# Vision tower of token scoring, recurrent attention and feed-forward: softmax in other batches, the gate by tanh, and the order of every engine written out

### What is the reference?

```python
# x: (16, 1, 1024, 256)
h = tanh(x @ W1 + b1); energy = h @ W2 + b2          # one energy per token
weights = softmax(energy, axis=1)                    # over an axis of length 1
h = (x * weights[..., None]).sum(axis=1)
# recurrence over the 16 steps, 32 blocks of 8x8 state per lane
k, v, q = layernorm(h) @ W_k.T, layernorm(h) @ W_v.T, layernorm(h) @ W_q.T
def step(S, kvq):
    k_norm = k_t / (norm(k_t) + 1e-6)
    retrieved = einsum('bnij,bnj->bni', S, k_norm)
    S_new = tanh(S + einsum('bni,bnj->bnij', v_t - retrieved, k_norm))
    Sq = einsum('bnij,bnj->bni', S_new, q_t)
    return S_new, Sq * silu(Sq)
h = h + recurrence
xg = layernorm(h).reshape(8, -1, 256)                # 8 groups of 2 steps
h = h + (xg @ W1[g].T + b1[g]) @ W2[g].T + b2[g]
```

### Which lines change?

Scoring and the loading of x go in pieces of 2, 2, 4, 4 and 4 steps, no longer 4, 4, 4, 4. Softmax, variances and gains go in batches of steps 0-1, 2-7 and 8-15; all are on ScalarE (exponential) and VectorE, none on GpSimd. Roots are taken in three sessions (steps 0-1, 2-5, 6-15), each with a load of the root table before it and of the other table after it. The gate is written as (1 + tanh(s/2)) times s^2/2, so ScalarE does a square and a tanh, where it did one silu. Every engine's loop over turns is replaced by a list of calls for the whole program, and many waits stand in this list instead of in the functions; folds are cut into pieces of one to eight matmuls. Nine warm-up matmuls at the start become six.

```diff
-BATCHES = [(0, 4), (4, 8), (8, 16)]
-PARTS = [(0, 1), (1, 2), (2, 4), (4, 8), (8, 10), (10, 12), (12, 14), (14, 16)]
-CHUNK = 4
-KEYS = [(0, 1), (1, 2), (2, 4), (4, 6), (6, 8), (8, 10), (10, 12), (12, 14), (14, 16)]
-REHEARSALS = 9
+PIECES = [(0, 2), (2, 4), (4, 8), (8, 12), (12, 16)]
+BATCHES = [(0, 2), (2, 8), (8, 16)]
+SCORED = [1, 3, 5]
+PARTS = [(0, 1), (1, 2), (2, 4), (4, 6), (6, 8), (8, 10), (10, 12), (12, 14), (14, 16)]
+SESSIONS = [(0, 2), (2, 6), (6, 16)]
+KEYS = [(0, 2), (2, 4), (4, 6), (6, 8), (8, 10), (10, 12), (12, 14), (14, 16)]
+REHEARSALS = 6
...
@gpsimd
-            def exponential(b):
-                lo, hi = BATCHES[b]
-                gp.wait_ge(e_ready, hi // CHUNK)
-                tt(shifted[:, lo:hi], energy[:, lo:hi], energy[:, lo:hi], ALU.subtract).then_inc(shifted_ok, 1)
-                gp.wait_ge(shifted_ok, b + 1)
-                tt(expo[:, lo:hi], eul[:, lo:hi], shifted[:, lo:hi], ALU.pow).then_inc(expo_ready, 1)
-            def weights(b):
...
-            def gains(b):
...
-            for n in range(STEPS):
-                if has(n - 1):
-                    query_product(n - 1, 1)
-                if n in WEIGHT_TURNS:
-                    weights(WEIGHT_TURNS[n])
-                if n in GAIN_TURNS:
-                    gains(GAIN_TURNS[n])
-                if has(n + 1):
-                    retrieve(n + 1, 0)
-                if n > 0 and n in EXP_TURNS:
-                    exponential(EXP_TURNS[n])
-                if has(n):
-                    query_product(n, 0)
-                for m in DEVIATIONS.get(n, []):
-                    layer_norm2(m)
-                if n not in (0, 2) and has(n + 2):
-                    unit_key(n + 2)
-                if has(n + 1):
-                    retrieve(n + 1, 1)
...
+            unit_key(1)
+            retrieve(1, 0)
+            retrieve(1, 1)
+            query_product(0, 0)
+            query_product(0, 1)
+            unit_key(2)
+            retrieve(2, 0)
+            retrieve(2, 1)
+            unit_key(3)
+            unit_key(4)
+            unit_key(5)
+            query_product(1, 0)
+            query_product(1, 1)
+            retrieve(3, 0)
...
+            query_product(3, 1)
+            unit_key(10)
+            unit_key(11)
+            unit_key(12)
+            retrieve(6, 0)
+            retrieve(6, 1)
+            unit_key(13)
+            query_product(4, 0)
+            unit_key(14)
+            unit_key(15)
+            query_product(4, 1)
+            retrieve(7, 0)
...
@tensor
-                fold(before, 0, FOLD_CUT)
...
-                fold(before, FOLD_CUT, OT)
...
+            fold(0, 7, 8)
+            delta(3, 0)
+            pe.wait_ge(key_ready, 6)
+            keys(6)
+            pe.wait_ge(dT_out, two(2, 0))
+            retrieved(3, 1)
+            turn_fold(0)
+            value(4, 0)
+            delta(3, 1)
...
@scalar
+            def session(i):
+
+                lo, hi = SESSIONS[i]
+                load_set(ACT.Sqrt, 2 * i + 1)
+                deviations1(i)
+                raw_norms(lo, hi)
+                load_set(ACT.Exp, 2 * i + 2)
...
             def gate(m):
                 act.wait_ge(read_ready, two(m, 1))
                 if m >= 1:
                     act.wait_ge(h2_ready, m)
-                fn(gate_b, read_sum[:, m % 2], ACT.Silu).then_inc(silu_ready, 1)
+                fn(half_sq[:], read_sum[:, m % 2], ACT.Square, scale=math.sqrt(0.5)).then_inc(gate_ready, 1)
+                fn(gate_b, read_sum[:, m % 2], ACT.Tanh, scale=0.5).then_inc(gate_ready, 1)
...
+            take_retrieved(1, 0)
+            session(1)
+            take_retrieved(1, 1)
+            take_query(0)
+            squash(1, 0)
...
+            squash(3, 1)
+            session(2)
+            take_retrieved(4, 0)
...
@vector
             def gated(m):
-                dve.wait_ge(silu_ready, m + 1)
-                tt(gate_b, read_sum[:, m % 2], gate_b, ALU.mult).then_inc(gated_ready, 1)
+                dve.wait_ge(gate_ready, 2 * (m + 1))
+                stt(gate_b, gate_b, 1.0, half_sq[:], ALU.add, ALU.mult).then_inc(gated_ready, 1)
...
+            moments_of(0, 2)
+            square_sums(0)
+            shift(0)
+            take_value_weights()
+            centre(2)
+            sum_reciprocals(0)
+            weights(0)
+            variances(0)
```

More of the change, by code:

```diff
@@ L11 @@
+import math
 from contextlib import ExitStack
@@ L65, in batch_of, with piece_of @@
     return next(b for b, (lo, hi) in enumerate(BATCHES) if lo <= step < hi)
+def piece_of(step):
+    return next(c for c, (lo, hi) in enumerate(PIECES) if lo <= step < hi)
 def reciprocals_for(step):
@@ L270, in _, with next_group, store @@
                 load_group(g)
[L271 to L280, removed]
+            def next_group(g):
+                sp.wait_ge(part_b_ready, KT * (g - RING + 1))
+                load_group(g)
+            def store(m):
+                sp.wait_ge(y_done, m + 1)
+                sp.dma_start(out[m], h2[:, m]).then_inc(stored, 16)
+            next_group(3)
+            next_group(4)
+            store(0)
+            next_group(5)
+            store(1)
+            next_group(6)
+            store(2)
+            next_group(7)
+            store(3)
+            store(4)
+            store(5)
+            store(6)
+            store(7)
+            store(8)
+            store(9)
+            store(10)
+            store(11)
+            store(12)
+            store(13)
+            store(14)
+            store(15)
             sp.wait_ge(stored, 16 * STEPS)
@@ new lines, in _ @@
+            pe.wait_ge(dT_out, two(1, 0))
+            retrieved(2, 1)
+            delta(2, 0)
+            pe.wait_ge(key_ready, 4)
+            keys(4)
+            delta(2, 1)
+            value(3, 0)
+            fold(0, 3, 5)
+            pe.wait_ge(key_ready, 5)
+            keys(5)
+            fold(0, 5, 6)
+            value(3, 1)
+            fold(0, 6, 7)
+            pe.wait_ge(dT_out, two(1, 1))
+            retrieved(3, 0)
+            fold(0, 7, 8)
+            delta(3, 0)
+            pe.wait_ge(key_ready, 6)
@@ new lines, in _ @@
+            keys(6)
[4 more added lines that the diff above has]
+            delta(3, 1)
+            pe.wait_ge(key_ready, 7)
+            keys(7)
+            pe.wait_ge(wc_ready, 1)
+            fold(1, 0, 1)
+            value(4, 1)
+            fold(1, 1, 2)
+            pe.wait_ge(dT_out, two(2, 1))
+            retrieved(4, 0)
+            fold(1, 2, 8)
+            pe.wait_ge(dT_out, two(3, 0))
+            retrieved(4, 1)
@@ new lines, in _ @@
+            delta(4, 0)
+            pe.wait_ge(h2_ready, 1)
+            query(4)
+            delta(4, 1)
+            pe.wait_ge(qry_taken, 5)
+            query(5)
+            value(5, 0)
+            turn_fold(1)
+            pe.wait_ge(wc_ready, 2)
+            fold(2, 0, 5)
+            pe.wait_ge(dT_out, two(3, 1))
+            retrieved(5, 0)
+            fold(2, 5, 6)
+            delta(5, 0)
+            fold(2, 6, 8)
+            pe.wait_ge(dT_out, two(4, 0))
+            retrieved(5, 1)
@@ new lines, in _ @@
+            value(5, 1)
+            turn_fold(2)
+            delta(5, 1)
+            value(6, 0)
+            pe.wait_ge(wc_ready, 3)
+            fold(3, 0, 8)
+            pe.wait_ge(dT_out, two(4, 1))
+            retrieved(6, 0)
+            value(6, 1)
+            delta(6, 0)
+            turn_fold(3)
+            pe.wait_ge(dT_out, two(5, 0))
+            retrieved(6, 1)
+            pe.wait_ge(wc_ready, 4)
+            fold(4, 0, 2)
+            delta(6, 1)
+            fold(4, 2, 3)
@@ new lines, in _ @@
+            value(7, 0)
+            fold(4, 3, 8)
+            pe.wait_ge(dT_out, two(5, 1))
+            turn_normal(0)
+            value(7, 1)
+            pe.wait_ge(h2_ready, 4)
+            query(6)
+            turn_fold(4)
+            pe.wait_ge(key_ready, 8)
+            feed_forward(0)
+            pe.wait_ge(wc_ready, 5)
+            fold(5, 0, 1)
+            pe.wait_ge(xn2T_ready, 1)
+            retrieved(7, 0)
+            fold(5, 1, 3)
+            delta(7, 0)
+            fold(5, 3, 8)
@@ new lines, in _ @@
+            pe.wait_ge(dT_out, two(6, 0))
+            retrieved(7, 1)
+            value(8, 0)
+            delta(7, 1)
+            turn_fold(5)
+            pe.wait_ge(h2_ready, 5)
+            query(7)
+            pe.wait_ge(wc_ready, 6)
+            fold(6, 0, 3)
+            pe.wait_ge(dT_out, two(6, 1))
+            turn_normal(1)
+            fold(6, 3, 8)
+            pe.wait_ge(xn2T_ready, 2)
+            retrieved(8, 0)
+            pe.wait_ge(y_done, 1)
+            feed_forward(1)
@@ new lines, in _ @@
+            turn_fold(6)
+            delta(8, 0)
+            value(8, 1)
+            pe.wait_ge(wc_ready, 7)
+            fold(7, 0, 3)
+            pe.wait_ge(dT_out, two(7, 0))
+            retrieved(8, 1)
+            value(9, 0)
+            fold(7, 3, 5)
```

(246 more changed lines are left out.)

708 lines of the change are left out of this document (445 added, 263 removed).

### Where does the old version spend its time?

The page is one execution under the profiler, slowest core; times in us unless marked ns, Lnnn a source line. Parts: engine busy times, 40 slices in busy tenths (PEclk is TensorE's granted clock), DMA queues, the critical chain, the costliest instruction groups (busy, mean ns, idle before and its releaser), DMA issues.

```text
span 206.3 us, 3184 instructions; the slowest of 8 cores (200.1 to 206.3 us)
## 1 busy us (share of the span) xinstructions
PE 179.1 (87%) x994; PEld 148.7 (72%) x994; DVE 160.2 (78%) x240; ACT 133.3 (65%) x332; POOL 147.6 (72%) x122
## 2 busy tenths in 40 slices
PE   6389799498889699499999999999999999999973
PEld 6339486396678586388787877878787878788852
DVE  2055996986968949498979897989798797979732
ACT  2107765176644768886868767876868677689730
POOL 2000269985577969689899999999999999977400
PEclk9859999889999999979999999999999999999999
DMA  7899998720000190004700750192039000000102
GB/s 140 203 222 358 295 280 293 304 124 3 3 0 2 19 380 11 0 0 158 277 3 0 255 205 3 22 337 100 3 121 332 30 4 25 2 25 6 51 25 76
DMA packets 7015, 24.24 MB, mean 117 GB/s; under 512 B 852, under 2 KB 3030, under 8 KB 4950
## 3 DMA queue, kind: packets, MB, share of 16 engines
q1 hardware_dynamic: 6848, 23.90, 35.6%
q10 hardware_dynamic: 150, 0.13, 0.4%
HBM read 21.93 MB, written 2.10 MB: 116 GB/s over the span
## 4 chain that ended last, share of the span: by engine, by line
PE 56%; ACT 13%; POOL 12%; issue 9%; DMA 5%; DVE 3%; ACTq 0%; POOLq 0%; SPq 0%; DVEq 0%
PE rec_b L409 14%; PE fold_b L568 13%; POOL ret_prod L345 10%; PE mix_b L552 7%; DMA xt<-x_cols 5%; PE qry_b L460 5%; PE del L568 3%; PE del L460 3%; PE mix_b L460 3%; ACT qry L738 2%; PE del L409 2%; ACT state L729 2%; PE fold_b L447 2%; PE fold_b L409 2%; ACT L704 1%
## 5 line engine op out<-in xcount | busy, mean ns | idle before, releaser
L345 POOL TENSOR_TENSOR ret_prod<-state,key 128x1024 f32<-128x1024 f32 x30 | 59.2, 1974 | 17.1 <-ACT state L729 17.0
L356 POOL TENSOR_TENSOR out_prod<-state,qry 128x1024 f32<-128x1024 f32 x32 | 66.8, 2088 | 4.1 <-ACT qry L738 3.1
L974 DVE SCALAR_TENSOR_TENSOR upd<-del,gain_sq,key 128x1024 f32<-128x1024 f32 x32 | 40.9, 1279 | 20.2 <-PE del L409 20.2
L568 PE MATMUL fold_b<-w1g,w2g 128*128 128x257 f32 x224 | 54.7, 388 | 0.0
L568 PEld LDWEIGHTS fold_b<-w1g,w2g 128*128 128x128 f32 x224 | 42.1, 198 | 5.1
L409 PE MATMUL rec_b<-ident,ret_prod 128*128 128x128 f32 x240 | 32.9, 281 | 8.3 <-POOL ret_prod L345 8.2
L992 DVE TENSOR_REDUCE read_sum<-out_prod 128x128 f32<-128x1024 f32 x32 | 38.6, 1208 | 0.0
L409 PEld LDWEIGHTS rec_b<-ident,ret_prod 128*128 128x128 f32 x240 | 27.1, 144 | 15.3 <-POOL ret_prod L345 13.5
L985 DVE TENSOR_TENSOR state<-state,upd 128x1024 f32<-128x1024 f32 x30 | 36.6, 1221 | 1.0
L729 ACT ACTIVATE state<-state 128x1024 f32<-128x1024 f32 x30 | 31.5, 1050 | 0.0
L335 POOL TENSOR_TENSOR key<-key,nrecip 128x256 f32<-128x256 f32 x15 | 11.0, 731 | 22.5 <-DVE nrecip L961 22.5
(11 more groups left out here) (134 smaller groups left out, 254.2 us busy)
## 6 DMA issues: line engine op xcount, KB each, us to landing
w1g<-ffn_w SPq DMA_DIRECT2D x8, 1028.0 KB, 6.0
w2g<-ffn_w SPq DMA_DIRECT2D x8, 1024.0 KB, 8.6
xt<-x_cols SPq DMA_DIRECT2D x4, 512.0 KB, 12.3
x<-x_rows SPq DMA_DIRECT2D x4, 512.0 KB, 12.3
out<-h SPq DMA_DIRECT2D x16, 128.0 KB, 1.7
wk_rows<-w_k SPq DMA_DIRECT2D x1, 256.0 KB, 2.7
wv_rows<-w_v SPq DMA_DIRECT2D x1, 256.0 KB, 10.5
wq_rows<-w_q SPq DMA_DIRECT2D x1, 256.0 KB, 13.6
```

Source lines behind the costliest of these rows:

```text
L345: tt(ret_prod[:, h].rearrange("p (c i) -> p c i", i=BLK), state[:, (n - 1) % 2, h].rearrange("p (c i) -> p c i", i=BLK), key[:, n, h * HKE ...
L356: tt(out_prod[:, h].rearrange("p (n i j) -> p j n i", i=BLK, j=BLK), state[:, n % 2, h].rearrange("p (j n i) -> p j n i", j=BLK, i=BLK), q ...
L568: last = mm(unit_bank(u)[:, 0:DIM + 1], w2g[:, g % RING, o, h * P:(h + 1) * P], w1g[:, g % RING, o, :], start=(o == 0), stop=(o == OT - 1) ...
L974: stt(upd[:].rearrange("p (j c) -> p j c", j=BLK).rearrange("p j (n i) -> p j n i", i=BLK), del_b[h][:, 0:P].rearrange("p (n i) -> p n i", ...
```

### What were the times without the change?

| | |
|---|---|
| time, median of 3 runs | 210.36 us (208.82 to 210.66) |
| time of the profiled execution | 208.14 us |
| its span on the slowest core | 206.3 us (all cores: 200.1 to 206.3) |
| PE busy | 179.1 us (87%) |
| DVE busy | 160.2 us (78%) |
| POOL busy | 147.6 us (72%) |
| ACT busy | 133.3 us (65%) |
| chain of work that ended last | PE 56%, ACT 13%, POOL 12%, issue 9%, DMA 5%, DVE 3% |
| ScalarE's table loads | 7, of 1.28 us each |

### What did the forecast say?

It saw two limits: early steps with GpSimd partly idle, and steps 7 to 15 with GpSimd and PE both nearly full. Terms -3 -6 -2 +1 = -10 us gave 200 us, range 193 to 207.

### Did it help?

Run time went down by 4.0%.

| | kernel before | changed kernel |
|---|---|---|
| median of the first timing | 210.51 us (208.82 to 212.08, 4 runs) | 201.82 us (201.43 to 203.91, 4 runs) |
| ratio | | 0.9604, 95% interval 0.9526 to 0.9681 |
| median of a second timing, on another occasion | 208.59 us (13 runs) | 199.41 us (4 runs) |
| its ratio | | 0.956, interval 0.9474 to 0.9647 |

A forecast was written before the change was run, and what follows sets the result against it.

The forecast's parts named there:

- Head: Up to the first retrieval: two-step scoring halves its matmuls to 1.9 us, bytes land about 1 us sooner; 3 us off.
- First six steps: First retrieval product to step 7's: softmax and gains leave GpSimd, unit keys fill its idle time, folds are cut; 6 us off.
- Steady steps: Steps 7 to 15: unit keys leave GpSimd, but PE's work is unchanged and nearly fills it; 2 us off over eight steps.
- Gate: In each step's gate on ScalarE: the second operation costs 1 us at most, as that engine is not full.
- forecast slower case: Early steps: queue-head waits on a semaphore stall other work some 2 us each, giving 213 us; slower by over 1%: 0.10.

### Why was the prediction right in its number and wrong in its places?

The prediction was 200 us (193 to 207), and 201.82 was measured, 199.41 on a second occasion. Its sum was -3 us for the head, -6 for the first six steps, -2 for the eight steady ones, +1 for the gate. That the total fits is luck: 9 us of it were looked for in two stages that hardly changed, and 6 us came from a stage that had no term. Point by point:

- **Head, -3 us: wrong.** The first retrieval product, of state and key on GpSimd, starts at 22.4 us before and 22.7 after (medians over 8 cores). Scoring did get shorter, as said: its matmuls ended at 12.1 us in the median before and 9.5 after, on core 3 at 12.3 and 10.4. But the keys now come in a first group of two steps (2.67 us of PE, a 1.02 us sum of squares on VectorE in place of 0.58), and the centring of the query weights (1.4 us) stands on VectorE ahead of the reciprocal of the softmax, which starts at 16.4 us in place of 14.9; the first outer product starts at 19.6 in both, and the unit key that the first retrieval needs at 22.6, not 21.6 (all on core 3). The step that failed is that a saving at the first link was carried to the last without a look at what the new order puts between.
- **First six steps, -6 us: wrong.** They take 71.8 us (22.7 to 94.5), not fewer than before's 71.6. The error was to take GpSimd's idle time there as a measure of what could be won. GpSimd lost work, but VectorE took it over and is busy 49.3 of the 50 us from 20 to 70 us, against 42.8. With the softmax back on GpSimd VectorE fell to 37.9 and the last product came 2.0 us later, so neither place is free. Which link bounds these steps is not shown.
- **Steady steps, -2 us: about half.** Steps 7 to 15 take 75.1 us in place of 76.3. The remark that both engines are nearly full there was right.
- **Gate, +1 us at most: not refuted.** With silu instead, the kernel took 198.51 us, against 199.41; by the ratios to the kernel before, 0.9445 and 0.956, the difference is 2.4 us, and the intervals of the two overlap.
- **Tail: no term, and it was the largest.** From the last retrieval product to the end 27.0 us pass before and 20.9 after, on every core of both traces. The prediction had read the diff's fold list as help for the early steps and did not follow which units were left at the end: unit 13 of the folding and the feed-forward of step 10 no longer stand behind the last delta (117 matmul instructions after the last product, now 90; 22.5 us of PE, now 17.9).

**The main cause** of the gain is therefore the order at the end: folding and feed-forward work is done between the pieces of the recurrence, which does not run slower for it, and what is left behind it runs with few waits. Of the 8.9 us on the slowest core 5.9 are this tail. That the place of the work decides shows in a run that only puts 28 matmul instructions of it, with their copies, back behind the last delta: 209.68 us, 1.005 of the kernel before, with the recurrence's last product within 1 us of where it was. That run overshoots: its tail is 32.4 us, as it has 8 instructions more behind the last delta than the kernel before, makes VectorE wait 10.5 us for PE, and ran part of the tail at a lower clock.

A shorter list alone does not do it. With whole folding units one turn earlier in the kernel before, PE has as little left behind the last delta as in the changed kernel (14.8 against 14.3 us of work), yet that stretch takes 22.0 us and not 17.3, at a granted clock of 1.00 and 0.99 (one middle core), since PE waits in it for VectorE and ScalarE. Its tail from the last product on is 26.1 us there, 0.9 less than in the kernel before. How much of the rest is PE's own order and how much VectorE's and ScalarE's was not separated.

The other 3.0 us of the 8.9 are that the slowest core ends its recurrence at 176.4 us, not 179.4. That part was not isolated. In the kernel before the cores' first product starts anywhere from 19.9 to 25.4 us, and the two latest cores are the two latest at the last product too. In the changed kernel it starts from 21.9 to 24.9 us, and the latest core there (24.9) has its last product at 175.0 us, as the median has; the slowest core loses its time later, with step 3 at 54.9 us where the median is 51.5. The move of the softmax may be a part: with it back on GpSimd one execution took 200.73 us.

Filling gaps is not the same as starting earlier. The variant with whole folding units one turn earlier took 2.45% longer than the kernel before (1.67 to 3.23), because PE's order then had transposes that waited 2.7 us for ScalarE's roots, with the recurrence's matmuls behind them. And amount is not place: with an eighth of the folding matmuls left out (PE's busy time fell by 3.7 us) the changed kernel took 197.67 us, 1.7 us less.

The forecast slower case, a wait at the head of a queue that stalls each early step, did not come in the changed kernel. One such wait did come in the variant with folds one turn earlier.

### What carries over to other kernels?

Where a recurrence runs at its own pace and other work fills in, list what each engine has left after the last step of the recurrence; that list can shrink while the recurrence stays as it was. Then look for waits inside the list: 18 instructions fewer gave 0.9 us where the waits stayed, 27 fewer gave 6.0 us where they went too. Cut the filling work into pieces small enough for the gaps and put the instructions that wait for another engine (here the transposes of a finished unit) later in the order than the work that feeds the recurrence. Do not price an early stage by one engine's idle time: follow the new order link by link, as moved work lands on some engine's queue.

### What did the runs show of the hardware?

**Small VectorE operations that took as long as a GpSimd product.** The gains of steps 8-15 are 128x8 elements. On VectorE at 18 us, with GpSimd idle, the 128x2 ones took 0.16 us; on GpSimd, in the kernel before, those of 128x8 took 0.20 to 0.23. In the changed kernel, core 3, timeline of GpSimd and of VectorE (start, us, instruction):

```profile
65.56 3.98 POOL L336 TENSOR_TENSOR out_prod<-state,qry 128x1024 f32<-128x1024 f32 x2
...
66.15 1.40 DVE L1373 TENSOR_TENSOR gain<-weight,rstd 128x8 f32<-128x8 f32 x1
67.58 1.90 DVE L1375 TENSOR_TENSOR gain_sq<-gain 128x8 f32<-128x8 f32 x1
```

The two GpSimd products end at about 67.55 (65.56 + 3.98/2) and 69.54 us; the VectorE operations end at 67.55 and 69.48. Each ended with a product. The norms of steps 2 and 3, two operations of 128x32 that can take 0.24 us each, took 3.98 us from 31.96, under two products that took 3.98 us from 31.93. With the softmax back on GpSimd the same two came just ahead of the products and took 0.38 us together. Core 3, VectorE, the changed kernel and that run:

```profile
31.96 3.98 DVE L1379 TENSOR_SCALAR norm<-raw_norm,gain 128x32 f32<-128x32 f32 x2
...
31.18 0.38 DVE L1411 TENSOR_SCALAR norm<-raw_norm,gain 128x32 f32<-128x32 f32 x2
```

By the Trainium skill ("GPSIMD Engine Reference", 1. Specifications) GpSimd's interfaces to SBUF are shared with VectorE, with contention for VectorE instructions of two SBUF inputs or in a two-port mode; the two gain operations above, with two inputs in SBUF, agree. A large part of VectorE's added busy time is thus waiting: putting six kinds of operation back on GpSimd took 11.3 us off VectorE in 50 us for 12 instructions.

**The clock after a gap, at the end of a kernel.** In the run with its tail put back, PE was busy for 5.84 us of the 10 from 170 us; the granted clock of the stretches 170-180, 180-184 and 184-191 us was 0.94, 0.71 and 0.76, levels between 2.4 and 1.2 GHz as means, and 1.00 from 191 on. On core 2 of the same run the clock fell earlier (0.83 in 170-180) and was 1.00 in 184-191; there the same sixteen matmul instructions took 3.75 us, not 5.42, and its tail was 30.9 us, not 32.4.

```profile
170.00:180.00 10.00, 5.84 (x32) 4.44 (x33) 9.89 (x14) 8.37 (x22) 10.00 (x8) 0.94 0.01 2
180.00:184.00 4.00, 2.55 (x8) 1.59 (x6) 2.71 (x4) 2.40 (x6) 2.27 (x3) 0.71 0.10 33
184.00:191.00 7.00, 6.53 (x23) 5.23 (x24) 0.00 (x0) 0.38 (x1) 0.95 (x1) 0.76 0.00 0
```

(Busy time by stretch, slowest core.) The Trainium skill ("TensorE: Matmul & The Clock Gate", HAM oscillation) describes gaps after which the clock is at half rate when the next work comes; the trace agrees, in that the fall follows PE's idle time and full rate returns under load. Work that is moved behind a wait can so cost more than its duration at full clock.
